# Beside-work and value sums of a two-attention block placed one to four units later

**Profile.** How to read it: one execution, slowest core, us unless ns; L and a number is a source line. 1 busy time by engine, 2 the same in 40 slices (tenths; PEclk the granted TensorE clock), 3 DMA queues, 4 the chain that set the end, 5 groups by cost and what they waited for, 6 DMA issues and landing times. The chain is left out here.

```text
span 5287.3 us, 175307 instructions
## 1 busy us (share of the span) xinstructions
PE 4880.4 (92%) x73203; PEld 3045.5 (58%) x73398; DVE 4016.9 (76%) x7817; ACT 3243.0 (61%) x4650; POOL 1948.2 (37%) x1177
## 2 busy tenths in 40 slices
PE   5899999999999699999999999999999999999996
PEld 2344444444444366666666666666666666666664
DVE  3566665665665588888888888888888888888887
ACT  2365564565464466666666666666666666666664
POOL 0001001101000355555545554555555454555543
PEclk8999999999999899999999999999999999999998
DMA  2000000000000221212212221221211221121113
GB/s 89 3 3 10 7 3 7 9 3 7 8 3 5 75 51 46 50 45 69 48 46 48 66 50 46 48 68 46 50 46 46 68 48 46 46 71 46 46 47 89
DMA packets 227361, 212.51 MB, mean 40 GB/s; under 512 B 78235, under 2 KB 195758, under 8 KB 225310
## 3 DMA queue, kind: packets, MB, share of 16 engines
q1 hardware_dynamic: 226590, 201.36, 15.1%
HBM read 66.93 MB, written 18.94 MB: 16 GB/s over the span
## 5 line engine op out<-in xcount | busy, mean ns | idle before, releaser
L1806 POOL TENSOR_TENSOR l_ROT<-l_ROT,l_T 128x1024 f32<-128x1024 f32 x392 | 920.1, 2363 | 1337.4 <-DVE l_T L1629 1337.4
L1812 POOL TENSOR_TENSOR l_ROT<-l_ROT,l_RN 128x1024 f32<-128x1024 f32 x390 | 733.8, 1902 | 298.7 <-ACT l_RN L1544 290.1
L589 ACT ACTIVATE b_PR<-b_SPO,b_NB 128x128 f32<-128x128 f32 (+3 forms) x1024 | 549.1, 560 | 304.3 <-DVE b_NB L896 301.2
L896 DVE CUSTOM_DVE_ANT_0 b_SPO<-banks,b_BIAS 128x128 f32<-128x128 f32 (+3 forms) x1024 | 481.8, 486 | 323.9 <-PE banks L319 323.4
L1495 ACT ACT_TABLE_LOAD x438 | 562.0, 1283 | 12.6 <-issue 4.8
L1620 DVE TENSOR_TENSOR l_ROT<-banks,l_ROPE 128x1024 f32<-128x1024 f32 x392 | 470.6, 1200 | 127.1 <-ACT l_SQ L1505 126.0
L1629 DVE TENSOR_TENSOR l_T<-banks,l_ROPE 128x512 f32<-128x512 f32 x784 | 500.2, 680 | 0.0
L329 PEld LDWEIGHTS banks<-w_ident,b_PR 128*128 128x128 f32 x2560 | 282.7, 142 | 361.3 <-ACT b_PR L589 205.5
L1635 DVE TENSOR_REDUCE l_SS<-l_SQ 128x16 f32<-128x1024 f32 x392 | 473.5, 1208 | 0.0
L329 PE MATMUL banks<-w_ident,b_PR 128*128 128x128 f32 x2560 | 451.3, 292 | 22.4 <-ACT b_PR L589 15.4
L1505 ACT ACTIVATE l_SQ<-banks 128x1024 f32<-128x1024 f32 x392 | 398.2, 1016 | 92.0 <-PE banks L1278 89.5
(11 more groups left out here) (198 smaller groups left out, 9344.1 us busy)
## 6 DMA issues: line engine op xcount, KB each, us to landing
l_VB<-l_VA SPq DMA_DIRECT2D x784, 128.0 KB, 2.3
l_XA<-scratch_x_work SPq DMA_DIRECT2D x51, 256.0 KB, 3.0
l_XR<-scratch_x_work SPq DMA_DIRECT2D x49, 256.0 KB, 3.4
scratch_x_work<-l_XO SPq DMA_DIRECT2D x48, 256.0 KB, 2.3
l_WQKV<-in_Wqkv SPq DMA_DIRECT2D x7, 1536.0 KB
l_XL<-l_XRES SPq DMA_DIRECT2D x193, 32.0 KB
l_XL<-l_XRES SPq DMA_DIRECT2D x193, 31.8 KB
b_PT<-scratch_ebrow SPq DMA_DIRECT2D x4, 1024.0 KB, 9.5
```

The lines of the kernel that those rows point to most:

```text
L589: act.activation(PR[u % NS][:, 0:n], SP_[u % NS][:, 0:n], ACT.Exp, bias=NBI[u % NS][:], scale=-1.0)\
L896: ve.tensor_tensor_reduce(out=SP_[u % NS][:, 0:n], in0=SC[u % NS][:, 0:n], in1=bias, scale=-1.0, scalar=3e38, op0=ALU.add, op1=ALU.min, ac ...
L1806: pool.tensor_tensor(x, x, T2[:, i, :], ALU.add).then_inc(done("ad"), 1)
L1812: pool.tensor_tensor(x, x, RN[:, LH * i:LH * i + LH].unsqueeze(2).broadcast_to([128, LH, LD]), ALU.mult).then_inc(done("nr"), 1)
```

**Starting point.**

| what | value |
|---|---|
| median of three runs | 5291.13 us |
| the profiled execution: its own time | 5289.32 us |
| the profiled execution: span | 5287.3 us |
| PE busy over the span | 92% |
| DVE, ACT, POOL busy over the span | 76%, 61%, 37% |
| PE busy in 100 us, 1000 to 1100 us / 1100 to 1200 us | 95.31 us / 91.96 us |
| DVE busy in the same two stretches | 61.46 us / 61.88 us |
| granted PE clock in the same two stretches | 1.00 / 0.98 |
| costliest work of the part that is changed: L329, 2560 matmuls | 451.3 us |

**Reference program.**

```python
h = _layernorm(x, axis=-1) * (1 + ca) + sa
x = x + ga * _L0_attn_ref(h)          # 16 heads of 8, q = k = v, causal, softmax
h = _layernorm(x, axis=-1) * (1 + cb) + sb
x = x + gb * _L0_ffn_ref(h, ...)      # 32 experts, grouped top-8 routing, one shared
h = _layernorm(x, axis=-1) * (1 + ca) + sa
x = x + ga * _L1_attn_ref(h, ...)     # q, k, v projections, position bias, causal, softmax
h = _layernorm(x, axis=-1) * (1 + cb) + sb
x = x + gb * _L1_ffn_ref(h, ...)      # six layers of local attention and a feed-forward part
```

**Patch.** On each engine the steps beside the units move to later unit numbers, and the value projections (`vals`) and the sums over values (`values`) two units later; the last group's sums stay after the last unit. No instruction is added or removed.

```diff
@@ -393,23 +393,23 @@
             last.then_inc(done("a1_wo"), 1)
 
         def beside_first(p, u):
-            if u == 0:
+            if u == 1:
                 turn_result(p)
-            elif u == 11:
+            elif u == 14:
                 turn(p, "a1_", XN, P[7])
-            elif u == 13:
+            elif u == 17:
                 project(p, 0)
-            elif u == 15:
+            elif u == 19:
                 project(p, 1)
 
         def beside_second(n, u):
-            if u == 0:
+            if u == 1:
                 outputs(n, "a0_", 0, P[7])
-            elif u == 2:
+            elif u == 4:
                 outputs(n, "a0_", 1, P[7])
-            elif u == 13:
+            elif u == 16:
                 turn(n, "m_", XN, P[7])
-            elif u == 15:
+            elif u == 19:
                 logits(n)
 
         def beside_experts(p, n, e):
@@ -434,28 +434,28 @@
                 if u >= LT:
                     transposes(b, a, u - LT)
                     g, at = divmod(u - LT, HPG * TT)
-                    if g and 1 <= at <= TT:
-                        if g == 1 and at == 1:
+                    if g and 3 <= at < 3 + TT:
+                        if g == 1 and at == 3:
                             if which and other is not None:
                                 wait(pe, "m_ex", other, 1)
                             elif other is not None:
                                 wait(pe, "a1_qkc", other, 2)
-                        values(b, a, g - 1, at - 1)
+                        values(b, a, g - 1, at - 3)
                 if which:
-                    if u in (4, 6, 8, 10):
-                        if u == 4:
+                    if u in (6, 8, 10, 12):
+                        if u == 6:
                             if other is not None:
                                 wait(pe, "a0_on", other, 2)
                             else:
                                 wait(pe, "a1_qkc", b, 2)
-                        vals(b, 1, u // 2 - 2)
+                        vals(b, 1, u // 2 - 3)
                     if other is not None:
                         beside_second(other, u)
                 else:
-                    if u in (2, 4, 6, 8):
-                        if u == 2 and other is not None:
+                    if u in (4, 6, 8, 10):
+                        if u == 4 and other is not None:
                             wait(pe, "m_gz", other, 1)
-                        vals(b, 0, u // 2 - 1)
+                        vals(b, 0, u // 2 - 2)
                     if other is not None:
                         beside_first(other, u)
             follow()
@@ -563,19 +563,19 @@
             act.activation(YT, P[7], ACT.Copy).then_inc(done("m_yt"), 1)
 
         def beside_first(p, u):
-            if u == 12:
+            if u == 15:
                 modulated(p, "a1_", HT, P[7], 1, 0)
-            elif u == 14:
+            elif u == 18:
                 biased(p, 0)
-            elif u == 16:
+            elif u == 20:
                 biased(p, 1)
 
         def beside_second(n, u):
             if u == 0:
                 out_copy(n, "a0_", NG - 1)
-            elif u == 14:
+            elif u == 17:
                 modulated(n, "m_", HT, P[7], 0, 3)
-            elif u == 16:
+            elif u == 20:
                 odds(n)
 
         def attention(b, which, other):
@@ -595,7 +595,7 @@
                 if u < UN:
                     exps(u)
                 g, at = divmod(u, HPG * TT)
-                if u < UN and g and at == LT + TT + 2:
+                if u < UN and g and at == LT + TT + 4:
                     out_copy(b, a, g - 1)
                 if other is not None:
                     (beside_second if which else beside_first)(other, u)
@@ -820,43 +820,43 @@
                 ve.tensor_copy(CB[:, :, 2, :], CHOSEN).then_inc(done("m_cb"), 1)
 
         def beside_first(p, u):
-            if u == 1:
+            if u == 2:
                 wait(ve, "m_z", p, 1)
                 if p >= 1:
                     ve.wait_ge(s_wk, p * 16)
                 gated(p, "m_gz", P[7].rearrange("p (t d) -> p t d", d=D), 1)
-            elif u == 2:
+            elif u == 3:
                 added(p, "m_gz", "m_x", X[p % 2])
-            elif u == 4:
+            elif u == 5:
                 wait(ve, "m_x", p, 1)
                 statistics(p, "a1_", X[p % 2])
             elif u == 6:
                 moments(p, "a1_")
-            elif u in (9, 10):
-                if u == 9 and p >= 1:
+            elif u in (10, 11):
+                if u == 10 and p >= 1:
                     wait(ve, "f_gm", p - 1, 1)
-                normal(p, "a1_", X[p % 2], ((0, 1), (2, 3))[u - 9])
+                normal(p, "a1_", X[p % 2], ((0, 1), (2, 3))[u - 10])
 
         def beside_second(n, u):
-            if u in (1, 3):
-                divided(n, "a0_", u // 2, P[7])
-            elif u == 4:
+            if u in (2, 5):
+                divided(n, "a0_", u // 4, P[7])
+            elif u == 6:
                 wait(ve, "a0_on", n, 2)
                 ve.wait_ge(s_gl, 32 * (n + 1))
                 gated(n, "a0_g", ON[:], 0)
-            elif u == 5:
+            elif u == 7:
                 if n >= 2:
                     ve.wait_ge(s_mid, 16 * (n - 1))
                 added(n, "a0_g", "a0_x", XNEXT)
-            elif u == 6:
+            elif u == 8:
                 wait(ve, "a0_x", n, 1)
                 statistics(n, "m_", X[n % 2])
-            elif u == 8:
+            elif u == 9:
                 moments(n, "m_")
-            elif u in (11, 12):
-                normal(n, "m_", X[n % 2], ((0, 1), (2, 3))[u - 11])
-            elif 18 <= u < 48:
-                route(n, u - 18)
+            elif u in (13, 14):
+                normal(n, "m_", X[n % 2], ((0, 1), (2, 3))[u - 13])
+            elif 21 <= u < 51:
+                route(n, u - 21)
 
         def second_done(p, e):
             if e in (2, 4):
@@ -903,13 +903,13 @@
                 if u >= LC and unit(u - LC)[1] < TT // 2:
                     copy_probabilities(ve, ve.tensor_copy, a, b, u - LC)
                 if which:
-                    if u in (5, 7, 9, 11):
-                        vals(b, 1, (u - 5) // 2)
+                    if u in (7, 9, 11, 13):
+                        vals(b, 1, (u - 7) // 2)
                     if other is not None:
                         beside_second(other, u)
                 else:
-                    if u in (3, 5, 7, 9):
-                        vals(b, 0, (u - 3) // 2)
+                    if u in (5, 7, 9, 11):
+                        vals(b, 0, (u - 5) // 2)
                     if other is not None:
                         beside_first(other, u)
 
```

**Predicted.** Up to about 1750 us TensorE was taken to bound the kernel. Gains of 12 + 8 + 3 less 3 us lost made 20 us, so 5271 us was predicted, range 5246 to 5294 us.

**Outcome.** Run time stayed within half a per cent, down by 0.46%.

| what | before | after |
|---|---|---|
| median | 5290.85 us (6 runs) | 5265.91 us (6 runs, 5261.82 to 5268.2) |
| the profiled execution: its own time, span | 5289.32, 5287.3 us | 5266.26, 5264.4 us |
| PE, DVE, ACT busy over the span | 92%, 76%, 61% | 93%, 76%, 62% |

The ratio of after to before is 0.9954, with a 95% interval from 0.9943 to 0.9964: faster by 24.9 us, 0.46%.

What follows compares the result with a forecast made beforehand.

Steps and rivals of the forecast that it cites:

- the part: The kernel up to about 1750 us, where TensorE was said to be busy 91 to 95 of every 100 us.
- its listed waits: TensorE's five waits between 400 and 1600 us, six batches: 44.3 us in all, 7.4 us a batch.
- nearly all the idle time stands in front of neighbouring work: TensorE's idle time up to about 1750 us: nearly all before neighbouring work reached before another engine has finished.
- the wait of the transposes for the normalized input: Three units' distance to VectorE instead of one: 10.5 us go, 1.75 us a batch, 12 us over seven.
- the waits for the activation: Before first attention's query projection and second's logits, 9.2 and 9.0 us: about 40% goes, 1.2 us a batch, 8 us.
- the key projection's wait: Keeps its two units, now behind ScalarE's copy of a 512-wide unit: its 1.43 us stay or grow a little.
- the way to the other side: ScalarE's chain late, key projection waits about 3 us, value sums and thinner start add 2 us a batch: 5298 us.
- The value projections, 3 us: They and the sum and statistics beside them move together by two: their 7.0 us mostly stay, 3 us counted as gain.
- The 3 us of losses: Less filler at each attention's start; value sums closer to the exponential of the logits and the key bias: 3 us lost.

**Why the prediction was right, and where its steps were not.**

The prediction was 5271 us, 20 us under before, and the measured median was 5265.91 us, 24.9 us under. The main cause of the measured outcome: TensorE, which bounds the part, idles less in front of the neighbouring batch's matmuls, because these now stand more units behind the step that they need, with more of TensorE's own work or a shorter wait for the other engine in between. Over six batches its idle time fell from 81.5 to 69.8 us, 11.7 of the 17.6 us by which these batches became shorter; the other 5.9 us are fewer stretches at a low clock. With only the steps from the normalized input on and the value sums moved late, and all the earlier ones as before, the kernel took 5263.21 us (before 5285.04 us on that chip), so the late steps carry the gain.

- That TensorE bounds the part and that its listed waits are what can be won: right. The idle time of a batch went from 13.5 to 11.7 us and a batch at full clock from 202.8 to 200.9 us. That nearly all the idle time stands in front of neighbouring work was too strong: the transposes of the probabilities, which are the units' own work, had 17.0 of the 81.5 us and stood in none of the prediction's rows. The Trainium skill, in "Perfetto Trace Analysis", section "Optimization Strategy", says to find the gaps on the engine one optimizes for and the instruction that releases each, and to let it start sooner. Closing part of those gaps paid here, with the 11.7 us of idle time.
- That the wait of the transposes for the normalized input goes entirely, 12 us over seven batches, because three units instead of one lie between them: this is the step that failed most. The wait fell from 10.5 to 4.8 us in six batches, 6.7 us over seven. There are three units only in the first attention, and there the 0.39 us a batch went entirely. In the second attention the normalized input moved to units 13 and 14 and its transpose to unit 16, which is two units instead of one, and 0.80 us of 1.36 us stayed. In the trace VectorE makes the second half of it behind a maximum over 512 columns and a copy (0.68 and 0.41 us) and ends at 1129.71, just ahead of the transposes at 1129.76. Two units can be enough: in the kernel before with the transposes and all behind them one unit later, this wait was gone in both attentions. With the transpose moved back so that it followed closely, this wait rose to 2.1 us a batch, and yet the idle time of a batch fell to 10.3 us against 11.7 us, because the two waits for the activation behind it vanished (5251.85 us, by its median faster, with intervals that touch). A wait of this chain can't be booked as won by itself.
- That about 40% of the waits for the activation goes, 8 us, and the rest stays because ScalarE's part stands behind exponentials and copies of long units: near in size, 18.2 fell to 12.3 us in six batches, 32%, 6.9 us over seven. The reason is what ScalarE's timeline of the kernel after shows ahead of the query projection:

```profile
1053.29 0.72 ACT L589 ACTIVATE b_PR<-b_SPO,b_NB 128x512 f32<-128x512 f32 x1 [0.33 <-DVE b_NB L896]
1053.92 0.47 ACT L594 ACTIVATE b_PT<-banks 128x384 f32<-128x384 f32 x1
1054.29 0.71 ACT L589 ACTIVATE b_PR<-b_SPO,b_NB 128x512 f32<-128x512 f32 x1
1054.90 0.77 ACT L542 ACTIVATE b_HT<-banks,b_MODT 128x512 f32<-128x512 f32 x1
```

  The transposes end at 1052.91, and the activation starts 2.0 us later, behind two long exponentials and a copy. With three units in between again, but everything from the transposes on two unit numbers earlier, it started 1.0 us after them, and with the same 1.8 us of TensorE's work in between the wait was gone. What the prediction did not weigh is how much work a unit holds. From the transposes to the query projection 2.8 us passed in before (1060.73 to 1063.56) and in after; the third unit raised TensorE's work in them only from 1.3 to 1.8 us. In another place three units held 2.8 us of work and took this wait away: the kernel before with only the projections and logits one unit later took 5248.35 us against 5287.91 us. So the large move was a weak way to use the distance. In the second attention it was the other way round. TensorE's work between the transposes and the logits stayed at 1.8 us, and the time between them fell from 3.3 us (1140.36 to 1143.64) to 2.8 us:

```profile
1129.76 0.66 PE L302 MATMUL banks<-w_ident,b_XN 128*128 128x128 f32 x4 [0.80 <-DVE b_XN L685]
...
1133.23 1.08 PE L380 MATMUL banks<-b_GW,b_HT 128*128 128x32 f32 x8 [1.04 <-ACT b_HT L542]
```

- That the key projection's wait stays or grows a little: right, 8.6 to 9.3 us in six batches. The about 3 us of the way to the other side did not come; it is 1.55 us a time.
- The value projections, 3 us: right in size, in part by luck. The idle time in front of them fell from 9.6 to 7.4 us in six batches, 2.6 us over seven, but the wait for VectorE's sum, the 7.0 us that the term was counted from, rose to 7.4 us; what went are their smaller waits.
- The 3 us of losses, from the thinner start of each attention and the value sums: under-sized, and in another place. The transposes of the probabilities idle 0.6 us a batch longer and the key projection 0.1 us, about 5 us over seven; the outputs' wait for VectorE, 0.3 us a batch and not in the sum, went and gives 2 us back. The value sums do not wait at their new units. At their old ones they would: with them alone put back the kernel took 5306.94 us, with 2.8 us of new waits a batch and a lower clock.
- The clock: missing from the sum. Less idle time gave about 14 us over seven batches (11.7 us in six) where 20 us were forecast. Short stretches at 1.2 GHz, which were in five of six batches before and in two of six after, cost 1.5 to 1.8 us each; with fewer of them TensorE's busy time in six batches fell by 5.9 us with the same matmuls. Of the 22.9 us between the spans, the six batches hold 11.7 us of idle time and these 5.9 us; the other 5.3 us lie ahead of them (2.8 us), behind them and in the local layers. The forecast came near because it booked too much for the waits and nothing for the clock.

In the kernel before, what came ahead of such a stretch can be read from TensorE's timeline:

```profile
1139.70 0.66 PE L302 MATMUL banks<-w_ident,b_XN 128*128 128x128 f32 x4 [1.36 <-DVE b_XN L685]
...
1143.64 1.08 PE L380 MATMUL banks<-b_GW,b_HT 128*128 128x32 f32 x8 [1.53 <-ACT b_HT L542]
...
1146.75 1.22 PE L319 MATMUL banks<-b_KF,b_QM 64*128 64x256 f32 x4
```

Two waits of 1.36 and 1.53 us lie within four us, and then the scores of 256 columns take 1.22 us instead of 0.70 us. The same stretches stayed, in five of six batches again, when two more matmuls in the experts made each batch about 2 us longer (13.4 us slower in all), so moving the waits by that much does not remove them.

That waits bring these stretches is likely and was not isolated, and the size of a wait does not decide it alone. The first batch of before has the same waits of 1.36 and 1.53 us, and its clock stays at 1.00. All six batches of the kernel after have waits of 0.80 and about 1.05 us in this place, and two of them have the stretch. With the transpose following closely, all five batches looked at have a wait of 1.70 us, and three have it. With only the late steps moved the waits are 0.89 and 1.05 us, and none of five has it; with only the projections and logits one unit later they are 1.36 and 0.63 us, and again none of five. What else decides stays open.

**What to carry to other kernels.**

Measure a distance between steps in the bounding engine's own work between them, not in units of the loop: three units held 1.8 us of TensorE's work in one place and 2.8 us in another, and only the second covered a chain of 2.8 us. Measure the chain again at its new place, because the other engine's list ahead of its step changes too: with three units between, ScalarE started its activation 2.0 us after the transposes in one place and 1.0 us in another. Book a chain of waits as one sum, since what one of them loses the next can gain. Then try the smallest move first: one unit for three matmul steps brought 39.6 us, the large rearrangement 24.9 us.

**What the runs showed of the hardware.**

The granted clock fell behind short waits in a stretch where TensorE was otherwise busy 93% of the time. It did so at the same place in five of six batches of the kernel before. Over 1144 to 1149 us of the kernel before:

```profile
1144.00:1149.00 5.00, 5.00 (x29) 3.70 (x30) 1.46 (x10) 2.46 (x7) 0.00 (x0) 0.66 0.00 0
```

TensorE was busy all of these 5 us, at a mean of 0.66 of full clock; ahead of them it had waited 1.53 us. A single wait of 1.94 us had the same effect in all five batches looked at of the kernel with the transposes one unit later. The Trainium skill, in "TensorE: Matmul & The Clock Gate", section "HAM oscillation — how this bites in real kernels", describes a matmul loop in which each wait for a transfer returns TensorE to the half clock. The traces agree that TensorE falls to the half clock behind waits, but here the waits are for VectorE and ScalarE, each is under 2 us, and the fall does not come each time. Such a stretch cost about as much as one more such wait, 1.5 to 1.8 us a batch, and 4.2 us a batch with the value sums put back (busy 193.42 instead of 189.23 us).
